# Prologue order, tokens normalised on ScalarE, keys taken in two parts, and the maxima of the next batch one step earlier in a fused attention block

## The chip, the cores and the metric

The kernel runs on one core of a Trainium2 chip. The core has a matrix engine (TensorE, PE in the profile), a vector engine (VectorE, DVE), a scalar engine (ScalarE, ACT), GpSimd (POOL) and SyncE (SP), which here only issues transfers (DMAs); ScalarE issues a few as well. The metric is the device time of one execution in microseconds (us), the median of several runs. TensorE's clock has two levels, 1.2 and 2.4 GHz; a view of the trace gives the granted clock as a share of the upper one.

## The reference, cut to what matters

Sixteen batch elements (B = 16) of 64 query tokens of width 128 attend to a context of 1601 rows, then to each other, then pass through a small mixture of experts. The change touches only the first block:

```python
def heads(x, W, b):                     # N_HEAD = 16, D_K = 8
    y = x @ W + b
    return y.reshape(B, -1, N_HEAD, D_K).transpose(0, 2, 1, 3)
q = heads(query, Wq, bq)                # query = layernorm(x), 16 x 64 tokens
k = heads(key_, Wk, bk)                 # key_ = value = context, 16 x 1601 rows
v = heads(value, Wv, bv)
scores = jnp.einsum('bhqd,bhkd->bhqk', q, k) / scale
scores = jnp.where(m > 0, scores, jnp.asarray(-10000.0, scores.dtype))
attn = jax.nn.softmax(scores, axis=-1)
x = jnp.einsum('bhqk,bhkd->bhqd', attn, v)
```

The 16 x 64 tokens are normalised (mean and variance over the 128 features) before the queries are computed.

## The kernel before

`cross_attention` handles one batch element after another (`b`), with work for `b + 1` and `b + 2` woven in. The instruction order of each engine is written out by hand, with semaphores between the engines. Per batch element:

- **T** (`turn_context`): TensorE turns the context tiles (13 tiles of 128 rows, the last of 65) into a 1024-column PSUM buffer `wide`; ScalarE copies them to `context_T`. Half 0 is tiles 0 to 7, half 1 the rest.
- **K** (`keys`): TensorE multiplies by `w_k`; ScalarE writes the rounded sum `keys_hi` (`key_hi`, L403), VectorE the remainder `keys_lo` (`key_lo`, L764), and SyncE moves 32-partition slices of both into `key_stack` (`relocate`, L251, 12 transfers a half).
- **V** (`values`): TensorE multiplies by `w_v`, ScalarE copies.
- **First pass** (`fill`, L576, and `unit`, L776): 26 blocks of scores in `scores_rows` (three buffers), which VectorE reduces to a maximum per query. `find_max` turns these into negated maxima (the last of its steps is L798), `max_rows` (L584, L585) turns them with TensorE, `copy_max` copies them (L803, L804), and `send_negmax` (L269) moves them by DMA into two rows of `q_pass`.
- **Second pass** (`scores`, L592): 13 tiles of scores less the maxima in `wide`, `exp` on ScalarE (L430), `pv` on TensorE (L625) into `out_acc`.

There are two `wide` buffers. T, K, V, the query matmuls (Q) and the 13 tiles take turns on them in a fixed order, `wide_uses`; a use waits until the use two places before it has been read (`await_turn`). While batch `b` is in its second pass, the first pass of `b + 1` runs in the same loop: `FILL_PLAN` says how many blocks go where in the six steps `i`, and `STEPS` which of T, K, V of a later batch follows each step. After step 4 all 26 blocks of `b + 1` have been issued, and step 5 holds tiles 10, 11 and 12, `max_rows(b + 1)` and V half 0 of `b + 2`.

Ahead of the loop stands a prologue. TensorE starts with idle matmuls on a block of ones (L642), turns the first 128 tokens, then runs T, Q, K and V of batch 0, then the 26 blocks of batch 0 with T and K of batch 1, the other 896 tokens (`turn_tokens(1)`, L516) and their four query matmuls (`query(1)` to `query(4)`, L532) in between. ScalarE rounds the queries of each group into `q_roles` and writes a full copy into `qfull` (two buffers), from which GpSimd computes the remainder (`query_lo`, L345). GpSimd also makes the mask terms (`marks`, L334) and spreads queries over head rows (`spread`, L325).

## Time and profile before

| | us |
|---|---|
| median of 3 runs | 722.57 |
| lowest and highest | 720.89, 723.73 |
| profiled execution | 720.34 |
| its span (first to last instruction) | 718.6 |
| TensorE busy | 660.1 (92%) |
| VectorE busy | 413.8 (58%) |
| ScalarE busy | 399.0 (56%) |
| GpSimd busy | 234.8 (33%) |

The rows of the profile give, for each group of instructions, where it stands in the span, how long it took, and in brackets how long the engine had been idle before it and which engine, line or DMA ended that. The end of a matmul is modelled, so the start of the next instruction tells more than the end of the last. Where a row says "x16" and the program issues 8 matmuls, each was recorded as two passes.

### The profile page before, as it was taken

Reading aid. Unit: us, or ns where it says so; the run is one execution under the profiler, and the core shown is the slowest. Engines: PE = TensorE matmul, PEld = TensorE weight load, DVE = VectorE, ACT = ScalarE, POOL = GpSimd, SP = SyncE. Lnnn points to the kernel's source line nnn. Section 1 sums busy time; section 2 is a strip of 40 time slices with the busy share of each in tenths; the row PEclk is TensorE's granted clock in tenths of the full one; section 3 lists DMA queues with packets and bytes.
Section 4 is the critical chain, followed back from the end, with each engine's and each line's share of the span. In section 5 each row is a group of like instructions: output and inputs, shape, how many; then the busy total and the mean of one; then the engine's idle time right before and its main releaser. Section 6 shows DMA issues by size and latency. Waiting matters only on the chain. (4 is left out here: it accounts for less than half of the span.)

```text
span 718.6 us, 17181 instructions
## 1 busy us (share of the span) xinstructions
PE 660.1 (92%) x6569; PEld 512.7 (71%) x6569; DVE 413.8 (58%) x1492; ACT 399.0 (56%) x539; POOL 234.8 (33%) x209
## 2 busy tenths in 40 slices
PE   8776999999999999999999999999887877999997
PEld 4545677777767767677786777767755565899987
DVE  4863766667666676756767567676418366321212
ACT  2462675665756657566665665656552573535250
POOL 3573334253332633336233352432016042112110
PEclk9995999999999999999999999999887898999999
DMA  8763465556565565755557555553312000011011
GB/s 164 186 153 80 112 150 126 142 127 153 140 136 142 122 148 124 162 143 115 136 130 166 142 117 131 136 115 73 87 52 62 1 1 16 1 47 43 29 44 31
DMA packets 61188, 75.22 MB, mean 105 GB/s; under 512 B 9480, under 2 KB 45568, under 8 KB 61088
## 3 DMA queue, kind: packets, MB, share of 16 engines
q1 hardware_dynamic: 59264, 72.68, 42.5%
q8 instruction: 74, 1.21, 0.7%
q10 hardware_dynamic: 1824, 1.12, 0.7%
q14 instruction: 26, 0.21, 0.1%
HBM read 33.59 MB, written 0.52 MB: 47 GB/s over the span
## 5 line engine op out<-in xcount | busy, mean ns | idle before, releaser
L776 DVE CUSTOM_DVE_ANT_0 masked_scores_junk<-scores_rows,mark_pass 128x512 bf16<-128x512 f32 (+1 forms) x512 | 267.2, 572 | 149.8 <-PE scores_rows L576 148.1
L430 ACT ACTIVATE probs<-wide 128x1024 f32<-128x1024 f32 (+1 forms) x208 | 210.1, 1021 | 155.2 <-PE wide L592 155.2
L576 PE MATMUL scores_rows<-key_stack,q_pass 96*128 96x512 f32 (+1 forms) x512 | 165.7, 411 | 5.5 <-DMA key_stack<-keys_lo 2.4
L592 PE MATMUL wide<-q_pass,key_stack 98*128 98x256 f32 (+1 forms) x832 | 142.5, 298 | 18.7 <-DVE keys_lo L764 9.5
L592 PEld LDWEIGHTS wide<-q_pass,key_stack 98*128 98x128 f32 (+1 forms) x832 | 118.5, 189 | 48.2 <-issue 43.2
L334 POOL TENSOR_SCALAR mark_pass<-mask_raw 128x1601 bf16<-128x1601 int32 x15 | 84.3, 5618 | 193.0 <-DMA mask_raw<-in_mask_BxSxS_if 160.7
L625 PE MATMUL out_acc<-probs,values 128*32 128x128 f32 (+1 forms) x3328 | 115.8, 278 | 0.3 <-ACT probs L430 0.3
L325 POOL TENSOR_TENSOR q_pass<-q_roles,constants 96x256 fp32r<-96x256 f32 x128 | 75.0, 613 | 100.4 <-PE wide L592 89.5
L576 PEld LDWEIGHTS scores_rows<-key_stack,q_pass 96*128 96x128 f32 x512 | 81.8, 193 | 33.3 <-DVE chunk_max L776 15.9
L625 PEld LDWEIGHTS out_acc<-probs,values 128*32 128x32 f32 (+1 forms) x3328 | 84.6, 110 | 29.2 <-issue 24.5
L1412 ACT ACTIVATE hidden<-moe_bank,b_cols 128x512 f32<-128x512 f32 x64 | 41.0, 689 | 50.0 <-PE moe_bank L1448 49.0
L1548 DVE SCALAR_TENSOR_TENSOR x_tokens<-moe_bank,gates,x_tokens 128x128 f32<-128x128 f32 x64 | 18.0, 344 | 71.9 <-PE moe_bank L1459 71.9
L561 PE MATMUL wide<-w_v,context_T 128*128 128x128 f32 (+1 forms) x416 | 55.4, 286 | 4.1 <-ACTq L451 2.3
L1459 PEld LDWEIGHTS moe_bank<-w,hidden 128*128 128x128 f32 x512 | 58.2, 192 | 0.5
L1459 PE MATMUL moe_bank<-w,hidden 128*128 128x128 f32 x512 | 58.3, 275 | 0.0
L561 PEld LDWEIGHTS wide<-w_v,context_T 128*128 128x128 f32 (+1 forms) x416 | 50.1, 194 | 8.1 <-ACT probs L430 4.7
L553 PE MATMUL wide<-context_T,w_k 128*128 128x512 f32 (+1 forms) x128 | 51.0, 520 | 1.1 <-DVE keys_lo L764 1.1
L403 ACT ACTIVATE keys_hi<-wide,b_k 128x1024 fp32r<-128x1024 f32 (+1 forms) x32 | 29.7, 928 | 30.6 <-PE wide L553 27.9
L776 DVE DVE_READ_ACCUMULATOR2_ANT chunk_max<- 128x1 f32 x512 | 42.3, 83 | 0.0
L764 DVE SCALAR_TENSOR_TENSOR keys_lo<-wide,b_k,keys_hi 128x1024 fp32r<-128x1024 f32 (+1 forms) x32 | 33.7, 1052 | 4.7 <-ACT keys_hi L403 4.7
L553 PEld LDWEIGHTS wide<-context_T,w_k 128*128 128x128 f32 x128 | 22.1, 192 | 17.4 <-issue 15.6
L394 ACT ACTIVATE context_T<-wide 128x1024 f32<-128x1024 f32 (+1 forms) x32 | 26.7, 834 | 13.4 <-PE wide L542 12.9
(173 smaller groups left out, 608.2 us busy)
## 6 DMA issues: line engine op xcount, KB each, us to landing
key_stack<-keys_hi SPq DMA_DIRECT2D x124, 128.0 KB, 2.4
mask_raw<-in_mask_BxSxS_if SPq DMA_DIRECT2D x32, 400.2 KB, 6.6
key_stack<-keys_hi SPq DMA_DIRECT2D x128, 72.1 KB, 2.1
context<-in_ctx SPq DMA_DIRECT2D x16, 512.0 KB, 5.0
key_stack<-keys_lo SPq DMA_DIRECT2D x64, 128.0 KB, 2.6
key_stack<-keys_lo SPq DMA_DIRECT2D x64, 72.1 KB, 2.1
context<-in_ctx SPq DMA_DIRECT2D x16, 256.0 KB
w<-in_L_ffn_w SPq DMA_DIRECT2D x16, 256.0 KB, 3.0
```

What stands on the lines that cost most here:

```text
L325: op = pool.tensor_tensor(out[:, :, h, :], qr[0:KS, :, b * SQ:(b + 1) * SQ], bd[:, h:h + 1].unsqueeze(1).to_broadcast([KS, NG, SQ]), ALU.mult)
L334: pool.tensor_scalar(a1[b % 2][:, :], mraw[:, :], 0, MARK, ALU.is_le, ALU.mult).then_inc(mark_ready, 1)
L430: nc.scalar.activation(probs[0:r, n % 3, :], bank(use)[0:r, :], ACT.Exp).then_inc(read_of(use), 1)
L553: last = nc.tensor.matmul(bank(use)[:, a - lo:z - lo], wk[:, :], ctxT[:, a:z], start=True, stop=True)
L561: last = nc.tensor.matmul(bank(use)[0:r, P * j:P * j + P], ctxT[:, P * t:P * t + r], wv[:, :], start=True, stop=True)
L576: last = nc.tensor.matmul(s1[n % 3][:, w * i:w * i + w], q1[b % 2][0:KS, P * j:P * j + P], kst[b % 2][0:KS, j // 2, 512 * c:512 * c + w], ...
L592: last = nc.tensor.matmul(s2[0:r, 256 * g:256 * g + 256], kst[b % 2][p0:p1, g, P * t:P * t + r], q2[b % 2][p0:p1, 256 * g:256 * g + 256], ...
L625: last = nc.tensor.matmul(po[32 * c:32 * c + 32, P * half:P * half + P], vx[0:r, b % 2, t, 32 * j:32 * j + 32], probs[0:r, (NT * b + t) % ...
L764: nc.vector.scalar_tensor_tensor(out=st_lo[:, lo:hi], in0=bank(use)[:, 0:hi - lo], scalar=bk[:, 0:1], in1=st_hi[:, lo:hi].bitcast(F32), op ...
L776: op = nc.vector.tensor_tensor_reduce(out=sjunk[:, n % 3, at:at + w], in0=s1[n % 3][:, at:at + w], in1=a1[b % 2][:, 512 * c:512 * c + w], ...
L1412: nc.scalar.activation(hT[:, par, c, 512 * th:512 * th + 512], ps[(k + 2) % 4][:, :], ACT.Relu, bias=col).then_inc(h_copied, 1)
L1459: last = nc.tensor.matmul(ps[6 + g][:, P * (n % 4):P * (n % 4) + P], hT[:, par, c, P * n:P * n + P], w2[:, par, c, :], start=(c == 0), sto ...
```

## The change

It has these parts.

1. **Idle matmuls:** three in place of six.
2. **First transfers:** the first 128 tokens, the query biases and the other tokens are loaded from SyncE's queue in place of ScalarE's; the other tokens now come after the mask of batch 0.
3. **Order on VectorE:** the constants `mark_rhs` (three instructions) are made after the first tokens are turned, in place of before they are normalised.
4. **Later tokens:** the other 896 tokens are normalised by ScalarE, as `rstd * x + shift`, where VectorE computes `shift = -mean * rstd`; before, VectorE did it with seven instructions.
5. **Keys in two parts:** `keys_hi` and `keys_lo` of half 0 are written 512 columns at a time. ScalarE may start on the first 512 when the first matmul is done (`keys_begun`).
6. **Mask of batch 1** is loaded before half 1 of the keys of batch 0 is moved.
7. **Queries:** V half 0 of batch 1 moves ahead of the four query matmuls, `max_rows(0)` goes between the third and the fourth, and `qfull` has four buffers, so that ScalarE no longer waits for GpSimd.
8. **Maxima by one DMA** in place of two.
9. **Step 5:** `pv` of tile 9 moves from ahead of `max_rows(b + 1)` to behind the scores of tile 12.

The diff, cut to its core:

```diff
-    uses += [("T", 1, 0), ("K", 1, 0), ("T", 1, 1), ("K", 1, 1), ("turn", 1)]
+    uses += [("T", 1, 0), ("K", 1, 0), ("T", 1, 1), ("K", 1, 1), ("turn", 1), ("V", 1, 0)]
     uses += [("Q", 1 + g) for g in range(NG)]
-    uses += [("V", 1, 0)]
...
-                sp.wait_ge(khi_ready, 2 * b + half + 1)
+                sp.wait_ge(khi_ready, 3 * b + 2 + half)
...
-                for r in range(2):
-                    sp.dma_start(q2[b % 2][KS + r:KS + r + 1, :].rearrange("p (k c) -> p k c", c=P).bitcast(F32),
-                                 mrow[NJ * r:NJ * r + NJ, b % 2, :]).then_inc(negmax_landed, 16)
-
+                sp.dma_start(q2[b % 2][KS:KS + 2, :].rearrange("r (k c) -> r k c", c=P).bitcast(F32),
+                             mrow[:, b % 2, :]).then_inc(negmax_landed, 16)
+
+            sp.dma_start(xall[:, 0, :], x_rows[0:P, :]).then_inc(x_landed[0], 16)
             sp.dma_start(cst[:, :], io["constants"]).then_inc(const_landed, 16)
...
             load_mask(0)
+            sp.dma_start(xall[:, 1:NTT, :], x_rows[P:TOK, :].rearrange("(t p) d -> p t d", p=P)).then_inc(x_landed[1], 16)
...
+            load_mask(1)
             relocate_half(0, 1)
-            load_mask(1)
...
+                for part, (lo, hi) in enumerate(KEY_PARTS[half]):
+                    if half == 0 and part == 0:
+                        act.wait_ge(keys_begun, b + 1)
+                    else:
+                        await_filled(act, use)
+                    at = lo - HALF[half][0]
+                    nc.scalar.activation(st_hi[:, lo:hi], bank(use)[:, at:at + hi - lo], ACT.Identity, bias=bk[:, 0:1]).then_inc(khi_ready, 1)
...
-                    if g >= 2:
-                        act.wait_ge(qlo_ready, g - 1)
...
+            act.wait_ge(shift_ready, 1)
+            for n in range(1, NTT):
+                nc.scalar.activation(xn[:, n, :], xall[:, n, :], ACT.Identity, bias=shift[:, n:n + 1], scale=rstd[:, n:n + 1]).then_inc(xn1_ready, 1)
...
-            for _ in range(6):
+            for _ in range(3):
                 nc.tensor.matmul(s1[0][:, :], many[:, 0:P], many[:, 0:512], start=True, stop=True)
...
-            for g in range(NG):
-                query(1 + g)
-                first_fills(2)
             values(1, 0)
-            first_fills(1)
+            first_fills(2)
+            query(1)
+            first_fills(3)
+            query(2)
+            first_fills(4)
+            query(3)
             max_rows(0)
+            query(4)
...
                     if i > 0:
                         pv(b, 2 * i - 2)
+                    if 0 < i < 5:
                         pv(b, 2 * i - 1)
...
                         scores(b, NT - 1, masked)
+                        pv(b, NT - 4)
                         pv(b, NT - 3)
```

**TensorE, end of the prologue, before**, from the other tokens on (L516). `q_pass_0` is the first pass's operand, so `scores_rows` rows are its blocks, eight small ones (128x66) among them; `w_q_roles` rows are a query matmul, `w_v` rows V half 0 of batch 1, and `neg_max_hi_lo` is `max_rows(0)`:

```order
L516 MATMUL wide<-constants,x_normed 128x128 x7
L576 MATMUL scores_rows<-key_stack,q_pass_0 128x512 x2
L532 MATMUL wide<-probs,w_q_roles 96x512
L532 MATMUL wide<-probs,w_q_roles 96x384
...
L576 MATMUL scores_rows<-key_stack,q_pass_0 128x66 x4
L561 MATMUL wide<-w_v,context_T 128x128 x8
L576 MATMUL scores_rows<-key_stack,q_pass_0 128x66 x4
L584 MATMUL scores_rows<-constants,neg_max_hi_lo 16x128
L585 MATMUL scores_rows<-ones,mark_sum 1x1
```

The same place after the change:

```order
L573 MATMUL wide<-w_v,context_T 128x128 x8
L588 MATMUL scores_rows<-key_stack,q_pass_0 128x512 x2
L542 MATMUL wide<-probs,w_q_roles 96x512
L542 MATMUL wide<-probs,w_q_roles 96x384
L588 MATMUL scores_rows<-key_stack,q_pass_0 128x512 x3
...
L588 MATMUL scores_rows<-key_stack,q_pass_0 128x66 x8
L542 MATMUL wide<-probs,w_q_roles 96x512
L542 MATMUL wide<-probs,w_q_roles 96x384
L596 MATMUL scores_rows<-constants,neg_max_hi_lo 16x128
L597 MATMUL scores_rows<-ones,mark_sum 1x1
```

V has moved ahead of the queries, all 26 blocks stand ahead of the third query, and the fourth query matmul follows `max_rows(0)`.

**TensorE, step 5 of a batch, before** (`out_acc` rows are `pv`, 8 matmuls a tile; the rows with `mark_rhs` and the branch rows belong to the branch for masked scores, which is not taken here, and stand for tile 11):

```order
L625 MATMUL out_acc<-probs,values 32x128 x16
L584 MATMUL scores_rows<-constants,neg_max_hi_lo 16x128
L585 MATMUL scores_rows<-ones,mark_sum 1x1
...
L592 MATMUL wide<-q_pass_0,key_stack 65x256 x4
L614 UNCONDITIONAL_BRANCH
L625 MATMUL out_acc<-probs,values 32x128 x8
L561 MATMUL wide<-w_v,context_T 128x128 x8
```

and after:

```order
L637 MATMUL out_acc<-probs,values 32x128 x8
L596 MATMUL scores_rows<-constants,neg_max_hi_lo 16x128
L597 MATMUL scores_rows<-ones,mark_sum 1x1
...
L604 MATMUL wide<-q_pass_0,key_stack 65x256 x4
L626 UNCONDITIONAL_BRANCH
L637 MATMUL out_acc<-probs,values 32x128 x16
L573 MATMUL wide<-w_v,context_T 128x128 x8
```

One tile's `pv` has moved from ahead of `max_rows` to behind tile 12.

## Rows read from the trace of the kernel before

**Rows 1.** Busy time by stage: core's PE, PEld, DVE, ACT, POOL; granted clock; DMA share, GB/s.

```profile
62.30:70.00 7.70, 7.64 (x28) 6.58 (x29) 3.43 (x11) 2.80 (x4) 0.00 (x0) 0.50 0.49 116
90.00:484.80 394.80, 380.37 (x4452) 291.83 (x4451) 264.93 (x979) 251.89 (x287) 151.87 (x130) 1.00 0.58 137
517.50:524.50 7.00, 7.00 (x83) 5.99 (x80) 0.42 (x1) 3.84 (x4) 0.00 (x0) 0.53 0.98 269
```

**Rows 2.** Timeline, start to first block: start, duration, engine, line [idle before <-releaser].

```profile
1.80 10.60 PE L642 MATMUL scores_rows<-q_pass 8*128 8x512 f32 x12 [1.80 <-DVE q_pass L812]
12.33 0.47 PE L516 MATMUL wide<-constants,x_normed 128*128 128x128 f32 x1
18.91 2.98 SPq L251 DMA_DIRECT2D key_stack<-keys_hi  x4
21.94 3.16 SPq L251 DMA_DIRECT2D key_stack<-keys_lo  x4
28.03 0.94 PE L576 MATMUL scores_rows<-key_stack,q_pass 96*128 96x512 f32 x3 [2.36 <-DMA key_stack<-keys_lo]
```

**Rows 3.** Timeline, other tokens to the first tile of the second pass.

```profile
39.60 0.93 PE L516 MATMUL wide<-constants,x_normed 128*128 128x128 f32 x7
41.63 1.72 PE L532 MATMUL wide<-probs,w_q_roles 128*96 128x512 f32 x4 [0.42 <-ACT probs L456]
49.05 8.17 POOL L345 TENSOR_TENSOR q_roles<-outs,q_roles 32x896 f32<-32x896 f32 x4
52.25 3.14 PE L561 MATMUL wide<-w_v,context_T 128*128 128x128 f32 x16 [2.27 <-ACTq L451]
58.58 0.38 PE L584 MATMUL scores_rows<-constants,neg_max_hi_lo 128*16 128x128 f32 x1 [2.50 <-DVE neg_max_hi_lo L798]
59.49 1.37 SPq L269 DMA_DIRECT2D q_pass<-neg_max_rows  x2
62.31 1.22 PE L592 MATMUL wide<-q_pass,key_stack 98*128 98x256 f32 x4 [3.23 <-DMA q_pass<-neg_max_rows]
```

**Rows 4.** Busy time by stage again, for the DMAs ahead of the first block.

```profile
7.00:19.00 12.00, 11.07 (x32) 6.13 (x31) 3.82 (x15) 3.26 (x6) 1.22 (x4) 1.00 1.08 191
```

**Rows 5.** One tile's instructions: count, duration in ns (min/median/max), first and last start.

```profile
L816 DVE TENSOR_SCALAR mark_rhs<-constants x3: 385/745/3591, 3.5 to 7.4; 64x512 bf16<-64x512 f32 x3
```

**Rows 6.** The page, costliest groups: busy us, mean ns of one | idle before, releaser.

```profile
L776 DVE CUSTOM_DVE_ANT_0 masked_scores_junk<-scores_rows,mark_pass 128x512 bf16<-128x512 f32 (+1 forms) x512 | 267.2, 572 | 149.8 <-PE scores_rows L576 148.1
L430 ACT ACTIVATE probs<-wide 128x1024 f32<-128x1024 f32 (+1 forms) x208 | 210.1, 1021 | 155.2 <-PE wide L592 155.2
```

**Rows 7.** Timeline, step 5 of one batch.

```profile
121.06 1.08 PE L625 MATMUL out_acc<-probs,values 128*32 128x128 f32 x32
121.41 0.82 DVE L764 SCALAR_TENSOR_TENSOR keys_lo<-wide,b_k,keys_hi 128x577 fp32r<-128x577 f32 x1
122.07 0.28 PE L584 MATMUL scores_rows<-constants,neg_max_hi_lo 128*16 128x128 f32 x1
122.54 1.21 PE L592 MATMUL wide<-q_pass,key_stack 98*128 98x256 f32 x8
123.68 0.65 PE L625 MATMUL out_acc<-probs,values 128*32 128x128 f32 x16
124.40 2.05 PE L561 MATMUL wide<-w_v,context_T 128*128 128x128 f32 x16
126.20 0.73 PE L592 MATMUL wide<-q_pass,key_stack 98*128 98x256 f32 x4
```

**Rows 8.** Waits from 90 to 484.8: in total, times, longest.

```profile
PE wide L592 <- DVE keys_lo L764: 8.1, 13, 0.7
```

**Rows 9.** Timeline: keys of half 0 in a batch, and the last two batches' border.

```profile
292.89 1.28 DVE L764 SCALAR_TENSOR_TENSOR keys_lo<-wide,b_k,keys_hi 128x1024 fp32r<-128x1024 f32 x1 [0.22 <-ACT keys_hi L403]
307.93 0.74 PE L592 MATMUL wide<-q_pass,key_stack 98*128 98x256 f32 x4 [0.33 <-DMA q_pass<-neg_max_rows]
515.68 0.74 PE L592 MATMUL wide<-q_pass,key_stack 98*128 98x256 f32 x4 [1.48 <-DMA q_pass<-neg_max_rows]
```

More of the change, by code:

```diff
@@ L276, in _ @@
             sp.dma_start(bk[:, :], io["bk"].rearrange("(p a) -> p a", a=1)).then_inc(wk_landed, 16)
+            with nc.allow_non_contiguous_dma(reason="a bias of 128 values"):
+                for r in range(3):
+                    sp.dma_start(bqr[32 * r:32 * r + 32, :], io["bq"].rearrange("(g c) -> c g", c=32)).then_inc(bq_landed, 16)
             sp.dma_start(ctxb[:, 0, 2, :, :],
@@ L374, in _ @@
         def _(act):
-            act.dma_start(xall[:, 0, :], x_rows[0:P, :]).then_inc(x_landed[0], 16)
             act.dma_start(wq[:, :], io["Wq"]).then_inc(wq_landed, 16)
-            with nc.allow_non_contiguous_dma(reason="a bias of 128 values"):
-                for r in range(3):
-                    act.dma_start(bqr[32 * r:32 * r + 32, :], io["bq"].rearrange("(g c) -> c g", c=32)).then_inc(bq_landed, 16)
-            act.dma_start(xall[:, 1:NTT, :], x_rows[P:TOK, :].rearrange("(t p) d -> p t d", p=P)).then_inc(x_landed[1], 16)
             act.wait_ge(many_ready, 1)
@@ L477, in _ @@
             copy_xnT()
+            copy_values(1, 0)
             mark_sum(0)
@@ L480, in _ @@
                 query_hi(1 + g)
-            copy_values(1, 0)
             def step(b, i):
@@ L553, in keys @@
                     last = nc.tensor.matmul(bank(use)[:, a - lo:z - lo], wk[:, :], ctxT[:, a:z], start=True, stop=True)
+                    if a == 0:
+                        last.then_inc(keys_begun, 1)
                 last.then_inc(wide_filled, 1)
@@ L761, in key_lo @@
                 use = ("K", b, half)
-                lo, hi = HALF[half]
-                dve.wait_ge(khi_ready, 2 * b + half + 1)
-                nc.vector.scalar_tensor_tensor(out=st_lo[:, lo:hi], in0=bank(use)[:, 0:hi - lo], scalar=bk[:, 0:1],
-                                               in1=st_hi[:, lo:hi].bitcast(F32), op0=ALU.add, op1=ALU.subtract).then_inc(read_of(use), 1)
+                for part, (lo, hi) in enumerate(KEY_PARTS[half]):
+                    dve.wait_ge(khi_ready, 3 * b + 2 * half + part + 1)
+                    at = lo - HALF[half][0]
+                    op = nc.vector.scalar_tensor_tensor(out=st_lo[:, lo:hi], in0=bank(use)[:, at:at + hi - lo], scalar=bk[:, 0:1],
+                                                        in1=st_hi[:, lo:hi].bitcast(F32), op0=ALU.add, op1=ALU.subtract)
+                op.then_inc(read_of(use), 1)
             def unit(b, f):
@@ L813, in _ @@
             token_stats(0, range(1))
-            dve.wait_ge(const_landed, 16)
-            for f, w in enumerate((1.0, -1.0, MARK_TO_MASKED)):
-                nc.vector.tensor_scalar(mrhs[:, f, :, :], ident[0:SQ, 0:SQ].unsqueeze(1).to_broadcast([SQ, 8, SQ]), w, None, ALU.mult)
-            token_norm(0, range(1))
+            token_norm()
             dve.wait_ge(wq_landed, 16)
@@ L823, in _ @@
             copy_xnT()
+            dve.wait_ge(const_landed, 16)
+            for f, w in enumerate((1.0, -1.0, MARK_TO_MASKED)):
+                nc.vector.tensor_scalar(mrhs[:, f, :, :], ident[0:SQ, 0:SQ].unsqueeze(1).to_broadcast([SQ, 8, SQ]), w, None, ALU.mult)
             dve.wait_ge(bq_landed, 48)
@@ L832, in _ @@
             key_lo(0, 1)
-            token_norm(1, range(1, NTT))
+            token_shift()
             for f in range(FILLS):
```

44 lines of the change are left out of this document (26 added, 18 removed).

## Prediction, before any run of the changed kernel

> **What bounds the kernel now.** I read the busy times by stage first. From 90 to 484.8, thirteen periods of the batch loop, TensorE is busy 380.4 of 394.8 us at a granted clock of 1.00 [rows 1]: it is the bound, and the edits inside a batch can win at most the 14 us it idles. From 62.3 to 70.0 and from 517.5 to 524.5 it is busy all the time, but at the lower level, 1.2 GHz [rows 1]: time lost to earlier idling. The timeline of the start comes next: TensorE's first 10.6 us go to idle matmuls, the first tokens are turned at 12.33, and the first block of scores starts at 28.03, when the last slice of the keys has landed [rows 2]. Then the stretch from the other tokens (39.60) to the first tile of the second pass (62.31): 22.71 us, in which TensorE waits 2.27 us for ScalarE (which itself waits for GpSimd's `query_lo`, 8.17 us for four), 2.50 us for VectorE's maxima and 3.23 us for their DMA [rows 3]. Most of the change works on these two stretches. Behind 536 nothing changes.
>
> **Idle matmuls and first tokens.** Six idle matmuls are twelve passes in 10.60 us, 0.86 us each [rows 2]. A pass of the same 512 columns takes 0.43 us at 41.63 (four in 1.72) [rows 3], so the idle ones ran at 1.2 GHz to the end, although the view's column reads 1.00 there. Three fewer take away six passes, 5.1 us: they end at 6.9. The tokens must be ready by then. Before, their normalisation stood behind `mark_rhs`, one of whose three instructions took 3.59 us where another took 0.39 [rows 5]; that row stretches beside GpSimd's clearing of the value buffer. Now it stands ahead, and `mark_rhs` is covered by the turning and the first query matmul. I put the first tokens at 7.2 in place of 12.33, and the keys of batch 0 five microseconds earlier, at about 13.9 in place of 18.9.
>
> The Trainium skill (TensorE: Matmul & The Clock Gate, What's actually happening) says that the default state is throttled and activity releases the throttle. By it 10.6 us of matmuls would have released it, the shorter row would too, and T, Q and K of batch 0 would run at 2.4 GHz: some 2.5 us less than I forecast. The trace disagrees: 12 passes at 0.86 us. The skill (SBUF — State Buffer, Who interferes with whom) also says of the port pair that VectorE and GpSimd share that whoever issues first has it and the other fully blocks. The 3.59 us row agrees. By it the normalisation, moved to about 4.2, may be held until GpSimd's second clearing ends near 7.2, and the first tokens come 0.6 us later.
>
> **From there to the first block.** SyncE needs 2.98 us to issue four slices of `keys_hi` and 3.16 us for four of `keys_lo`, and the last lands 2.9 us behind (21.94 + 3.16 to 28.03) [rows 2]. Behind keys at 13.9 it would be free at about 14.3, since five more transfers now stand in its queue: 14.3 + 3.0 + 3.2 + 2.9 gives 23.4. But from 7 to 19 the DMA engines are full (share 1.08) at 191 GB/s [rows 4], and what must have landed before the first block (0.5 MB of tokens, 0.8 of context each for batches 0 and 1, 0.8 of mask, 1.5 of key slices, 0.3 of weights and the rest, 4.7 MB) takes 24.6 us at that rate. I take 24.0: minus 4.0 us. The ends are 22.5 and 28.0, the latter if the DMAs are the whole bound. TensorE now idles longer between V and the first block (2.36 us before [rows 2]), so more of the blocks run at 1.2 GHz: plus 0.7, between 0 and 1.5. The normalisation on ScalarE costs nothing: seven small instructions in that idle stretch, beside waiting SyncE. Moving the mask ahead of the second half of the keys costs SyncE two issues (about 1.2 us) and delays those slices; the blocks that need them come only after fifteen others, so I cost it at nothing, and at 1 us if that cover fails.
>
> **From the other tokens to the second pass.** Count from 39.60 as 0. V of batch 1 takes the place of the first query matmul, at 2.0 (41.63 [rows 3]; the same buffer is awaited), and lasts 1.8 (124.40 to 126.20 [rows 7]). Nine blocks are left. At about 0.6 us each on VectorE (0.57 and a short read [rows 6]) they need 5.4 us, and the queries that stand among them (1.26 us each: four passes less the overlap [rows 3]) starve VectorE for about 1.6: the last block is reduced at 10.8. From the last block to `max_rows` it was 2.5 us [rows 3]; with the group before it still in VectorE's queue, `max_rows` comes at 12.7. From there to the first tile it was 3.73 us (58.58 to 62.31), of which the second DMA's issue is 0.69 (half of 1.37) [rows 3], now gone: 12.7 + 3.0 = 15.7. The fourth query (14.5 at its end) fits in. ScalarE has the values, the mask sum and eight copies of about 1.02 us [rows 6]; its last ends near 15.2, and that is the buffer of the second tile. So 22.7 becomes 15.7: minus 7.0. The ends: minus 3.0, if only the 2.27 us wait and one DMA issue go, and minus 8.5, if VectorE never starves.
>
> **The clock behind it.** Before the second pass TensorE had idled in four pieces, and worked at 1.2 GHz to 70.0: 7.64 us busy [rows 1], half of which would be saved at the upper level. I take minus 3.5 of that 3.8; the other end is 0. For it speaks that only idle pieces of 1 to 1.5 us are left.
>
> **Keys in two parts, in the loop.** TensorE waits 8.1 us in 13 periods for `keys_lo` [rows 8]. The cause is ScalarE's and VectorE's two 1024-column instructions in a row. But in the period shown VectorE was held only 0.22 us by ScalarE [rows 9]; before that it was reducing a block. From 1.28 us for 1024 columns [rows 9] and 0.82 for 577 [rows 7] an instruction has 0.23 us of fixed time, and two in a row cost 0.14 more than one. So 0.22 less 0.14: minus 0.08 a batch, 1.1 in 14. The ends are 0 and the whole 0.62 each.
>
> **`pv` of tile 9, in the loop.** In [rows 7] `max_rows` starts at 122.07 and tile 11 at 122.54. Tile 11 uses the buffer of K half 1, which `keys_lo` has read at 122.23 (121.41 + 0.82), and it starts 0.31 later. That instruction stands behind the same chain of maxima and isn't moved. So `pv` of tile 9 (0.51, half of 121.06 to 122.07) leaves a place in which TensorE now waits for VectorE, and stands behind tile 12, where it takes time. Step by step from 121.06: before, 1.01 + 0.47 + 1.14 + 0.72 + 1.80 = 5.14; now tile 11 still at 1.48, then 1.14, two `pv` 1.01 (the 0.72 held 0.21 of waiting for the exponential of tile 11, covered now), V 1.80: 5.43. That is **plus 0.29** a batch. The earlier maxima matter only where the DMA was last: in two of the 13 periods, as at 307.93 [rows 9], about 0.6 us more was spent, and there the result is minus 0.3. 12 x 0.29 - 2 x 0.3 = plus 2.9. With the keys: plus 1.8 for the loop; ends minus 6 and plus 5. ScalarE's exponential of tile 12 now waits for `pv` of tile 9, about 0.2 us, inside slack.
>
> **The last border.** There is no V, and the tile waited 1.48 us for the DMA [rows 9]: half a microsecond of `pv` moves into it and 0.69 of issue goes, minus 0.7. If the clock then stays up, TensorE doesn't spend 517.5 to 524.5 at a granted 0.53 [rows 1]: half of 7.0 at most, 2.3 by my count since ScalarE's exponentials (1.02 us each [rows 6]) are then nearly the bound. Minus 3.0 together, minus 0.7 at the other end.
>
> **The sum.** -4.0 + 0.7 - 7.0 - 3.5 + 1.8 - 3.0 = -15.0. The profiled execution's span of 718.6 becomes 703.6, its 720.34 us 705.3; the median of the runs is 2.2 above that execution, so 722.57 becomes **707.6 us**.
>
> **The rivals.**
> - *The clock stays low.* The idle pieces that remain (about 2.4 us around `max_rows`, 1.4 at the last border) are enough. For it: the clock fell before on pieces of 1.5 to 2.4 us [rows 3, 9]. 707.6 + 3.5 + 2.3 = 713.4. Chance 0.16.
> - *The DMAs bound the start.* The first block stays near 28, plus 3.3: 710.9. For it: share 1.08 [rows 4]. Against it: the share from 5 to 7 was low, and no new bytes are moved. 0.12.
> - *The keys' wait goes whole.* If the earlier ScalarE part lets VectorE read the keys ahead of the block, 14 x 0.54 = 7.6 more: 700.0. 0.12.
> - *The change does little of what it says:* first block at 28, the middle stretch only 2.3 shorter, the clock low twice: 707.6 + 3.3 + 4.7 + 5.8 = 721.4, no change. 0.06.
> - *Slower.* ScalarE becomes late at every border: the exponential of tile 12 behind `pv` of tile 9, then the mask sum, the copy of V and the next batch's first exponential, on which TensorE's next T, K or V waits. At 1.4 us a batch, 14 batches cost 19.6: 727.2. It decides from 1.1 us a batch. Against it: I count 0.2 us and over 0.5 us of slack. 0.04.
> - *Idle matmuls do raise the clock*, in other executions than the one recorded: T, Q and K of batch 0 run at 2.4 GHz. Six passes of 512 columns' worth (8 + 8 short ones and 4 long) at 0.43 in place of 0.86 us are minus 2.5: 705.1. It is what the page on the clock in the Trainium skill, cited above, would give. 0.04.
>
> **How the numbers follow.** The forecast has 0.46, with its own range 704 to 711.5. The range 702 to 715 leaves out 721.4, 727.2 and two thirds of the case at 700: 0.18. A measurement can tell 0.5%, 3.6 us. Faster by more: 0.46 + 0.16 + 0.12 + 0.12 + 0.04 = 0.90; no change 0.06; slower 0.04.
>
> **What would show it.** First tokens turned near 7.2; first block near 24; 15.7 us from the other tokens to the first tile; granted clock 1.00 in the 8 us behind it; in a period, tile 11 still 0.31 behind `keys_lo` with TensorE idle before it, and the period 0.2 longer; the wait for `keys_lo` of half 0 near 0.55. I am wrong if `keys_lo` of half 1 moves with the maxima, or if the first block doesn't move with the keys.

## Result, and the profile after

| us | before | after |
|---|---|---|
| median (lowest to highest) | 721.73 (720.83 to 723.73) | 715.24 (713.13 to 716.02), 4 runs |
| profiled execution, its span | 720.34, 718.6 | 713.13, 711.3 |

The kernel before has one run more here than in the table ahead of the prediction. The ratio is 0.9904, with a 95% interval of 0.9874 to 0.9933: faster by 6.5 us, where 15 had been forecast. The time lies just above the range of 702 to 715. The sign was right, the size was not. Cut at the same points of the program, the two spans differ so (the last two cuts are the first tile of the last batch, and the first bias matmul behind the cross attention):

| stretch | before | after | difference | forecast |
|---|---|---|---|---|
| start to first block | 28.03 | 27.70 | -0.33 | -4.0 |
| to the other tokens | 11.57 | 12.90 | +1.33 | +0.7 |
| to the first tile of the second pass | 22.71 | 16.41 | -6.30 | -7.0 |
| period of batch 0 | 33.61 | 32.36 | -1.25 | -3.5 |
| 13 periods | 394.29 | 395.95 | +1.66 | +1.8 |
| border to the last batch | 25.47 | 24.92 | -0.55 | -0.7 |
| last batch | 22.91 | 21.80 | -1.11 | -2.3 |
| the rest | 180.01 | 179.26 | -0.75 | 0 |

The sum is -7.3, the forecast -15.0. The first row alone is 3.7 of the 7.7 missing.

The start in the timeline of the changed kernel, answering to [rows 2, 5] (start, duration, engine, line, idle before and what ended it):

```profile
1.80 5.48 PE L654 MATMUL scores_rows<-q_pass 8*128 8x512 f32 x6 [1.80 <-DVE q_pass L836]
4.22 2.84 DVE L755 TENSOR_SCALAR x_normed<-x_tokens,ln_mean_var,ln_rstd 128x128 f32<-128x128 f32 x1
7.21 0.47 PE L526 MATMUL wide<-constants,x_normed 128*128 128x128 f32 x1
13.85 2.50 SPq L255 DMA_DIRECT2D key_stack<-keys_hi  x4
16.40 2.56 SPq L255 DMA_DIRECT2D key_stack<-keys_lo  x4
27.70 1.62 PE L588 MATMUL scores_rows<-key_stack,q_pass 96*128 96x512 f32 x3 [7.25 <-DMA key_stack<-keys_lo]
```

Tokens at 7.21 and key slices from 13.85 are where the prediction put them. The normalisation took 2.84 us beside GpSimd's second clearing of the value buffer (4.02 to 6.98), where it took 0.35 before, but the idle matmuls covered it. The last slice was issued by 18.96 and landed 8.7 us later; before, it was 2.9. TensorE idles 7.25 us in place of 2.36. The busy times by stage say what the DMAs did meanwhile (columns as in [rows 1, 4]):

```profile
7.00:14.00 7.00, 6.31 (x24) 4.64 (x24) 3.55 (x15) 3.52 (x7) 0.75 (x3) 1.00 1.08 229
14.00:17.00 3.00, 2.19 (x14) 1.55 (x13) 3.00 (x7) 0.65 (x1) 3.00 (x5) 1.00 1.21 66
17.00:22.00 5.00, 2.78 (x23) 2.35 (x21) 4.65 (x14) 4.33 (x8) 5.00 (x8) 0.98 1.14 235
22.00:30.00 8.00, 2.31 (x8) 1.94 (x9) 1.39 (x5) 2.55 (x7) 0.83 (x2) 0.50 1.03 244
```

From 14 to 17 the DMA engines are full (share 1.21) and move 66 GB/s, against 229 to 244 around it. Something slow is in the queues in that stretch, and it isn't the number of bytes. From 22 to 30 the granted clock is 0.50.

The middle stretch, answering to [rows 3]:

```profile
40.60 1.70 PE L526 MATMUL wide<-constants,x_normed 128*128 128x128 f32 x7
49.24 4.11 POOL L353 TENSOR_TENSOR q_roles<-outs,q_roles 32x896 f32<-32x896 f32 x2 [8.42 <-ACT outs L453]
51.98 1.40 DVE L820 TENSOR_SCALAR neg_max<-row_max,max_floor 128x8 f32<-128x8 f32 x1
53.84 0.28 PE L596 MATMUL scores_rows<-constants,neg_max_hi_lo 128*16 128x128 f32 x1 [1.84 <-DVE neg_max_hi_lo L822]
57.01 0.74 PE L604 MATMUL wide<-q_pass,key_stack 98*128 98x256 f32 x4 [1.09 <-DMA q_pass<-neg_max_rows]
```

The wait of 2.27 us for ScalarE is gone. `max_rows` comes 13.24 behind the other tokens, where 12.7 was forecast. `neg_max`, an instruction on 8 columns, took 1.40 us, and it ended (53.38) with GpSimd's second `query_lo` (53.35).

The clock behind it, and in the last batch, answering to [rows 1]:

```profile
59.20:62.80 3.60, 3.60 (x17) 3.50 (x17) 1.46 (x6) 1.44 (x2) 3.25 (x5) 0.53 0.51 123
62.80:70.00 7.20, 7.08 (x94) 5.49 (x94) 6.18 (x19) 4.32 (x6) 0.00 (x0) 1.00 0.78 201
512.20:519.20 7.00, 6.13 (x96) 4.74 (x99) 0.28 (x1) 4.46 (x5) 0.00 (x0) 1.00 0.93 256
```

Behind the first tile the low level lasts 3.6 us (59.2 to 62.8), where it was 7.7, and it is gone in the last batch. There TensorE is no longer busy all the time (6.13 of 7.00), so less is won than half.

In the loop, the waits from 89 to 484.8, and step 5 of a batch, answering to [rows 7, 8]:

```profile
PE wide L604 <- DVE keys_lo L787: 12.8, 24, 0.7
```

```profile
114.80 0.82 DVE L787 SCALAR_TENSOR_TENSOR keys_lo<-wide,b_k,keys_hi 128x577 fp32r<-128x577 f32 x1
114.96 0.28 PE L596 MATMUL scores_rows<-constants,neg_max_hi_lo 128*16 128x128 f32 x1
116.04 1.21 PE L604 MATMUL wide<-q_pass,key_stack 98*128 98x256 f32 x8 [0.68 <-DVE keys_lo L787]
117.17 1.08 PE L637 MATMUL out_acc<-probs,values 128*32 128x128 f32 x32
```

TensorE now waits for `keys_lo` twice a batch, 24 times in 13 periods for 13. The new wait stands ahead of tile 11, 0.57 to 0.68 us, because `keys_lo` of half 1 hasn't moved and the `pv` that stood there has.

### The profile page after: what moved, and what is told of

Its sections match the earlier page's. It is cut to its first block and busy times, and to the rows that moved or that the text cites. A ratio compares the mean times of both kernels' runs of the same rounds, so it can differ in the third digit from the quotient of the medians.

```text
span 711.3 us, 17186 instructions
## 1 busy us (share of the span) xinstructions
PE 649.0 (91%) x6563; PEld 507.4 (71%) x6563; DVE 411.2 (58%) x1502; ACT 408.1 (57%) x562; POOL 234.6 (33%) x209
## 3 DMA queue, kind: packets, MB, share of 16 engines
q8 instruction: 74, 1.21, 0.7%
## 5 line engine op out<-in xcount | busy, mean ns | idle before, releaser
L604 PE MATMUL wide<-q_pass,key_stack 98*128 98x256 f32 (+1 forms) x832 | 140.1, 294 | 18.6 <-DVE keys_lo L787 14.5
L604 PEld LDWEIGHTS wide<-q_pass,key_stack 98*128 98x128 f32 (+1 forms) x832 | 116.1, 185 | 47.8 <-issue 42.7
L409 ACT ACTIVATE keys_hi<-wide,b_k 128x512 fp32r<-128x512 f32 (+1 forms) x48 | 33.8, 705 | 22.1 <-PE wide L563 20.4
L787 DVE SCALAR_TENSOR_TENSOR keys_lo<-wide,b_k,keys_hi 128x512 fp32r<-128x512 f32 (+1 forms) x48 | 35.6, 769 | 1.6 <-ACT keys_hi L409 0.6
```

What stands on the lines that cost most here:

```text
L604: last = nc.tensor.matmul(s2[0:r, 256 * g:256 * g + 256], kst[b % 2][p0:p1, g, P * t:P * t + r], q2[b % 2][p0:p1, 256 * g:256 * g + 256], ...
L787: op = nc.vector.scalar_tensor_tensor(out=st_lo[:, lo:hi], in0=bank(use)[:, at:at + hi - lo], scalar=bk[:, 0:1], in1=st_hi[:, lo:hi].bitca ...
```

## Experiments

Ratios are to the kernel before, which ran beside each group on the same chip. The groups are r0 to e4, e5 to e8, e9 to e11, and e12 alone; medians of different groups are best compared by their ratios. The positions are from each run's one profiled execution, the mean period from the 13 of the loop. That execution was the slowest of its kernel for e4, e6, e11 and e12 and the fastest for e5, e9 and the changed kernel of the section above, so positions and medians don't always agree.

| run | median | ratio (95%) | first block | other tokens | first tile | mean period | bias matmul |
|---|---|---|---|---|---|---|---|
| r0_after (the change) | 714.94 | 0.991 (0.989 to 0.993) | 28.50 | 41.39 | 57.57 | 30.42 | 531.55 |
| e1_idle6 | 713.87 | 0.988 (0.985 to 0.991) | 27.87 | 40.75 | 56.94 | 30.46 | 531.29 |
| e2_ones_late | 712.33 | 0.987 (0.985 to 0.989) | 26.01 | 38.71 | 54.91 | 30.47 | 530.98 |
| e4_pv_back | 708.91 | 0.983 (0.981 to 0.986) | 28.36 | | 57.34 | 30.12 | 528.54 |
| e5_keys_one | 715.45 | 0.992 (0.990 to 0.994) | 28.20 | 40.62 | 56.82 | 30.65 | 532.89 |
| e6_neg_two | 716.36 | 0.993 (0.990 to 0.995) | 28.83 | 42.47 | 58.89 | 30.51 | 536.43 |
| e7_rows96 | 714.97 | 0.991 (0.988 to 0.994) | 28.07 | 41.22 | 57.45 | 30.45 | 531.71 |
| e8_best | 705.64 | 0.978 (0.975 to 0.981) | 24.98 | 38.52 | 54.47 | 30.11 | 525.62 |
| e9_bridge | 707.41 | 0.982 (0.980 to 0.983) | 25.24 | 36.74 | 53.07 | 30.12 | 522.70 |
| e10_pool_wait | 705.83 | 0.978 (0.976 to 0.981) | 25.14 | 38.25 | 53.24 | 30.14 | 522.63 |
| e11_ctx1 | 704.26 | 0.977 (0.975 to 0.979) | 22.13 | 34.77 | 53.04 | 30.11 | 524.41 |
| e12_all | 704.63 | 0.975 (0.972 to 0.978) | 22.66 | 35.71 | 52.30 | 30.12 | 522.57 |

### What holds the first block

**r0_after** is the changed kernel again, beside which the runs of its group were compared.

> The changed kernel again, on the same chip as the three below, as the yardstick for them. Expected: about 7 us under the kernel before (the profiled pair differed by 7.3 us in the span), first block at 27.7, period 30.4 to 30.5 us.

**e1_idle6**: six idle matmuls again.

```diff
-            for _ in range(3):
+            for _ in range(6):
                 nc.tensor.matmul(s1[0][:, :], many[:, 0:P], many[:, 0:512], start=True, stop=True)
```

> The changed kernel with six idle matmuls again in place of three. Theory A, the transfers ahead of the key slices in SyncE's queue bound the first block: the first tokens are turned 5.1 us later (12.3), but the first block stays at 27.7 to 28.5, and the time rises by 0 to 1 us. Theory B, the work on TensorE bounds it: first block near 32.8, time plus 5.

Everything up to the key slices came 5.1 us later (tokens at 12.33, slices from 19.01), and the first block came no later:

```profile
27.87 1.62 PE L588 MATMUL scores_rows<-key_stack,q_pass 96*128 96x512 f32 x3 [2.29 <-DMA key_stack<-keys_lo]
```

So removing three idle matmuls won nothing that these runs can tell (713.87 and 714.94, intervals overlapping): the DMAs were the bound already.

**e2_ones_late**: the changed kernel fills four rows of `key_stack` with ones by four transfers early in SyncE's queue. Each writes 25.6 KB into a single partition. They are issued behind the slices here, and TensorE's wait for them moves from ahead of the first block to ahead of the second pass.

```diff
-            sp.wait_ge(many_ready, 1)
-            for k in range(2):
-                for r in range(2):
...
             relocate(0, 0, 1)
+            sp.wait_ge(many_ready, 1)
+            for k in range(2):
+                for r in range(2):
...
-            pe.wait_ge(ones_landed, 64)
...
             query(4)
 
+            pe.wait_ge(ones_landed, 64)
```

> The changed kernel with the four transfers that write a row of ones into the key stacks moved behind the first key slices. Only the second pass needs them. Theory A1, these four are what is slow: each writes 25.6 KB into one partition, and the DMA engines read as full at 50 to 90 GB/s from 14 to 17 us. Then that stretch runs at 200 GB/s or more, the first block comes at 24 to 25 and the time falls by 2.5 to 4 us. Theory A2, the bytes ahead of the keys bound it (0.1 MB less of 4.7): first block at 27.2, time minus 0.5.

The first block comes at 26.01, 2.5 us earlier, and the median falls by 2.6. The same three microseconds, for the changed kernel run beside it and then for this one:

```profile
14.00:17.00 3.00, 2.18 (x14) 1.55 (x13) 3.00 (x8) 0.65 (x1) 3.00 (x5) 1.00 1.17 52
```

```profile
14.00:17.00 3.00, 2.18 (x14) 1.55 (x13) 3.00 (x7) 0.65 (x1) 3.00 (x5) 1.00 1.22 279
```

52 GB/s becomes 279 at the same full share. The four transfers were what filled the engines. That TensorE's wait for them moved as well isn't the reason: in the changed kernel GpSimd runs eight instructions of `spread` in a row from 18.23 to 22.83, and waits for the same four transfers ahead of the fifth. So they had landed by 20.5, and the first block came at 27.70. In e2 this `spread` waits 6.1 us for them.

**e11_ctx1** (based on e8_best, below): the context of batch 1 is loaded behind those slices, too.

```diff
-            load_ctx(1)
...
             relocate(0, 0, 1)
+            load_ctx(1)
```

> Edit against e8_best: the context of batch 1 (0.8 MB) is loaded behind the first half's key slices in place of ahead of them, and so ahead of the row-of-ones transfers. Theory 1 (once the slow transfers are out of the way, the first block is bound by the bytes ahead of it): the slices land 2 to 3 us earlier, first block at 22 to 23 in place of 24.98, but turn_context(1) behind three blocks then waits for its data to about 26; the time from start to other tokens (38.52) falls by 0 to 1.5 us, whole time 703.5 to 706. Rival A (the slices take their time whatever else is in the queues: many packets of their own): first block stays at 24.5 to 25. Rival B (the context comes so late that TensorE loses more than it wins): other tokens at 39.5 or later, 706.5 or more.

```profile
22.13 0.94 PE L588 MATMUL scores_rows<-key_stack,q_pass 96*128 96x512 f32 x3 [2.02 <-DMA key_stack<-keys_lo]
23.79 1.91 PE L552 MATMUL wide<-constants,context 128*128 128x128 f32 x8 [0.72 <-DMA context<-in_ctx]
36.94 0.50 PE L588 MATMUL scores_rows<-key_stack,q_pass 96*128 96x512 f32 x1 [1.01 <-DMA key_stack<-keys_lo]
38.57 2.05 PE L573 MATMUL wide<-w_v,context_T 128*128 128x128 f32 x16 [1.13 <-DVE keys_lo L785]
```

Another 2.9 us, the 0.8 MB of context taken from ahead of the slices: with the slow transfers gone it is bytes. The other tokens come 3.75 us earlier, but the slices of the second half still land at 36.9, and two new waits (1.01 and 1.13) leave 1.4 us at the first tile.

### What the edits in the loop cost

**e4_pv_back**: `pv` of tile 9 ahead of `max_rows` again, all else as changed.

```diff
-                    if 0 < i < 5:
                         pv(b, 2 * i - 1)
...
-                        pv(b, NT - 4)
```

> The changed kernel with pv of tile 9 put back ahead of the maxima. My step said that its move costs 0.29 us a batch, since tile 11 waits for keys_lo of half 1 either way: tile 11 waits for nothing but 0.1 us, the period falls from 30.46 to about 30.2, the last border rises by 0.5, and the time falls by 3 us. Rival: moved maxima do help elsewhere, and putting it back costs time: period 30.5 or more, time plus 0 to 3 us.

The mean period falls from 30.42 to 30.12: -0.30, where the prediction had +0.29 for the opposite. The wait for `keys_lo` (between 90 and 480) goes back from 12.5 us in 24 waits to:

```profile
PE wide L604 <- DVE keys_lo L785: 5.3, 12, 0.6
```

By medians this kernel is 6.0 us faster than the changed one. Start to bias matmul it is 3.0: 3.9 are won in the 13 periods, and the last batch gives 1.4 back (23.15 us for 21.77), since there the clock fell again, as before the change:

```profile
505.40:512.00 6.60, 6.60 (x76) 5.47 (x76) 0.42 (x1) 2.96 (x3) 0.00 (x0) 0.50 1.10 298
```

In e8_best, with the same order, it stayed up in the profiled execution (last batch 21.14 us). The rest of the 6.0 isn't in the profiled pair, whose execution of e4_pv_back was the slowest of its five.

**e5_keys_one**: keys of half 0 in one part.

```diff
-KEY_PARTS = [[(0, 512), (512, 1024)], [(1024, SK)]]
+KEY_PARTS = [[(0, 1024)], [(1024, SK)]]
```

> The changed kernel with the keys of half 0 taken in one part again (ScalarE and VectorE, 1024 columns). My step: the two parts win 0.08 us a batch, so the period rises from 30.4 to 30.5 and the time by 1 us. Rival, by the period of the run with pv put back (30.1 against 30.3 of the kernel before): the parts win about 0.2 us a batch, the wait for keys_lo of half 0 goes from 0.41 back to 0.6 us, period 30.6, time plus 3 us.

The mean period rises from 30.42 to 30.65. So two parts win 0.23 a batch, where 0.08 was forecast. The keys of half 0 on VectorE, in two parts (the profiled changed kernel) and in one (this run):

```profile
104.74 1.40 DVE L787 SCALAR_TENSOR_TENSOR keys_lo<-wide,b_k,keys_hi 128x512 fp32r<-128x512 f32 x2
```

```profile
103.61 1.28 DVE L784 SCALAR_TENSOR_TENSOR keys_lo<-wide,b_k,keys_hi 128x1024 fp32r<-128x1024 f32 x1 [0.28 <-ACT keys_hi L406]
```

The price of the second instruction is 0.12 (0.14 in the forecast). What it buys is larger: from the end of VectorE's instruction before, `keys_lo` starts at once in place of 0.28 us later. In the period shown that makes 0.16 of the 0.23; the rest isn't traced. In time the two kernels can't be told apart (715.45 and 714.94).

**e6_neg_two**: the maxima by two DMAs again.

```diff
-                sp.dma_start(q2[b % 2][KS:KS + 2, :].rearrange("r (k c) -> r k c", c=P).bitcast(F32),
-                             mrow[:, b % 2, :]).then_inc(negmax_landed, 16)
+                for r in range(2):
+                    sp.dma_start(q2[b % 2][KS + r:KS + r + 1, :].rearrange("p (k c) -> p k c", c=P).bitcast(F32),
+                                 mrow[NJ * r:NJ * r + NJ, b % 2, :]).then_inc(negmax_landed, 16)
```

> The changed kernel with the maxima sent by two transfers again. My step: only the places where the transfer came last feel it, the start of the second pass (plus 0.7) and the last border (plus 0.7, and more if the clock falls there, up to plus 3): time plus 1.4 to 4 us, period unchanged. Rival: the loop needs it too, period plus 0.1 or more.

```profile
55.27 0.28 PE L597 MATMUL scores_rows<-constants,neg_max_hi_lo 128*16 128x128 f32 x1 [1.89 <-DVE neg_max_hi_lo L823]
58.89 1.22 PE L605 MATMUL wide<-q_pass,key_stack 98*128 98x256 f32 x4 [0.66 <-DMA q_pass<-neg_max_rows]
```

From `max_rows` to the first tile it is 3.62 us, 3.17 with one DMA (53.84 to 57.01). The border to the last batch is 25.47 for 24.92. One DMA is worth about 0.5 us at each of the two borders (0.69 in the forecast), and at most 0.09 a period inside (30.51 for 30.42). In time it isn't shown: 716.36 and 714.94, with overlapping intervals. The rest of what the table shows (bias matmul 4.9 us later) lies in stretches ahead of `max_rows` (1.1) and in the period of batch 0 (33.57 for 31.83), this being the slowest execution of its six.

**e8_best**: e2_ones_late and e4_pv_back together.

> The changed kernel with two edits of the runs before together: the rows of ones written behind the first key slices, and pv of tile 9 put back. If they are independent (2.6 and 6.0 us under the changed kernel on the first chip), 8 to 9 us under it: about 706, first block at 26, period 30.1. Rival: both move the same idle time, and together they give less than 6.

705.64 us, 9.3 below the changed kernel's 714.94 (by the ratios, 0.978 and 0.991, it is 9.4). The two gains, 2.6 and 6.0, add up to 8.6: they are independent within the intervals.

### What the clock and GpSimd cost

**e7_rows96**: the three idle matmuls on 96 rows of ones in place of 8.

```diff
+        many96 = q1[1][0:KS, 0:NG * SKP // 8].bitcast(F32)
...
-                nc.tensor.matmul(s1[0][:, :], many[:, 0:P], many[:, 0:512], start=True, stop=True)
+                nc.tensor.matmul(s1[0][:, :], many96[:, 0:P], many96[:, 0:512], start=True, stop=True)
```

> The changed kernel with the three idle matmuls on 96 rows of ones in place of 8. Theory: the idle matmuls on 8 rows do not raise TensorE's clock (all of them and the matmuls behind them to about 12 us have the duration of 1.2 GHz), those on 96 rows do: the last of them, or the transposes and query matmuls behind, have half the duration, 0.21 in place of 0.42 us, and K of batch 0 ends 2 us earlier; the first block doesn't move, being bound by transfers, and the time stays within 1 us. Rival: any matmul counts alike, and no duration changes.

```profile
1.81 5.49 PE L655 MATMUL scores_rows<-q_pass 96*128 96x512 f32 x6 [1.81 <-DVE q_pass L837]
7.44 1.91 PE L553 MATMUL wide<-constants,context 128*128 128x128 f32 x8
```

5.49 us for six passes, and eight turns in 1.91 us, the figures of the changed kernel (5.48, and 1.91 in r0_after); the eight turns take 1.04 us at the upper level (e9, below). The few rows weren't the reason.

**e9_bridge** (on e8_best): five idle matmuls of `w_k` and real data between V and the first block.

```diff
             values(0, 1)
+            for _ in range(5):
+                nc.tensor.matmul(s1[0][:, :], wk[:, :], ctxT[:, 0:512], start=True, stop=True)
             pe.wait_ge(ones_ready, 2)
```

> Edit against the faster version e8_best (row-of-ones transfers issued behind the first half's key slices, pv of tile 9 back ahead of the maxima): five more idle matmuls on the full array (w_k by the first 512 columns of context_T, results not used) between V half 1 of batch 0 and the first block, about 0.86 us each, 4.3 us in all, into the 4.42 us that TensorE idles there. In e8_best the granted clock is 0.50 from 22 to 28 and the three blocks and eight turns behind the wait run at the lower level. Theory 1 (TensorE's clock fell because it idled, and full-size matmuls hold it): clock 1.00 from 22 to 30, first block still near 25.0, first block to other tokens 13.5 becomes about 11.8, whole time 1.5 to 2 us less, about 704. Rival A (idle matmuls do nothing for the clock, as those at the start did nothing on 8 or on 96 rows): clock 0.50 from 22 to 28 again, same time as e8_best within 1 us. Rival B (they end late and delay the first block): first block at 25.5 or later, nothing won.

Timeline, then the stage from 22 to 30, first of e8_best and then of this kernel:

```profile
20.26 4.46 PE L667 MATMUL scores_rows<-context_T,w_k 128*128 128x512 f32 x10
25.24 0.94 PE L588 MATMUL scores_rows<-key_stack,q_pass 96*128 96x512 f32 x3 [0.52 <-DMA key_stack<-keys_lo]
26.02 1.04 PE L552 MATMUL wide<-constants,context 128*128 128x128 f32 x8
```

```profile
22.00:30.00 8.00, 4.83 (x16) 3.70 (x17) 3.16 (x11) 3.44 (x8) 2.33 (x4) 0.58 0.92 175
```

```profile
22.00:30.00 8.00, 7.36 (x26) 3.76 (x25) 3.75 (x12) 4.01 (x9) 2.61 (x5) 1.00 0.95 187
```

The clock stays at the upper level, the eight turns take 1.04 us in place of 1.91, and first block to other tokens is 11.50 us in place of 13.54. In the trace that is 2.0 us won, of which 1.4 are left at the first tile (the maxima's DMA is waited for 1.11 us in place of 0.42), and the bias matmul comes 2.9 us earlier. About 704 was expected; the median is 707.41, above that of e8_best, and the profiled execution was the fastest of the four (704.61). So the effect on the clock is shown, and a gain in time isn't; the section on the hardware says how much the time behind the bias matmul moves about.

**e10_pool_wait** (on e8_best): GpSimd's second to fourth `query_lo` wait for the maxima of batch 0.

```diff
             for g in range(NG):
+                if g == 1:
+                    pool.wait_ge(negmax_ready, 1)
                 query_lo(g)
```

> Edit against e8_best: GpSimd starts the second to fourth query_lo only when the maxima of batch 0 are done (negmax_ready). In e8_best the instruction that makes neg_max (128x8, otherwise 0.23 us) took 1.42 us and ended in the same 0.05 us as GpSimd's second query_lo; in the changed kernel 1.40 us, likewise. Theory 1 (GpSimd's long instruction holds VectorE's small one): neg_max takes 0.23 us, max_rows starts 1.2 us earlier behind the third query (near 50.1 for 51.3), the idle time ahead of it falls from 1.86 to about 0.7 us, the first tile comes about 1.2 us earlier, and the granted clock behind it may stay at 1.00, which would give another 2 to 3 us; whole time 702 to 704.5. Rival A (the instruction took 1.42 us for a cause of its own, a wait on a semaphore or the first use of an operation): unchanged. Rival B (GpSimd's remaining query_lo and its spread for batch 2 come late and TensorE waits for them in batch 1): q_pass waits appear near 85, nothing won.

```profile
49.44 0.23 DVE L820 TENSOR_SCALAR neg_max<-row_max,max_floor 128x8 f32<-128x8 f32 x1
50.13 0.28 PE L598 MATMUL scores_rows<-constants,neg_max_hi_lo 128*16 128x128 f32 x1 [0.67 <-DVE neg_max_hi_lo L822]
50.16 6.27 POOL L353 TENSOR_TENSOR q_roles<-outs,q_roles 32x896 f32<-32x896 f32 x3 [1.35 <-DVE neg_max_hi_lo L822]
```

`neg_max` takes 0.23 us in place of 1.42, and TensorE idles 0.67 in place of 1.86 ahead of `max_rows`. GpSimd's instruction held VectorE's for 1.2 us. The first tile comes 14.99 behind the other tokens, for 15.95 in e8_best. The granted clock behind it still fell, to 0.79 in the mean from 53.2 to 61.2, and the median of 705.83 lay above the 702 to 704.5 that were expected, level with e8_best.

**e12_all** (on e8_best): e10 and e11, two idle matmuls on real data ahead of the first block and one behind the fourth query, in the wait for the maxima's DMA.

> Edits against e8_best, together: the context of batch 1 behind the first half's key slices, GpSimd's second to fourth query_lo behind the maxima of batch 0, two full-array idle matmuls (1.7 us) between V and the first block, and one (0.86 us) behind the fourth query matmul, in the 1.04 us that TensorE then waits for the DMA of the maxima. Theory 1 (TensorE waits, in turn, for the bytes ahead of its key slices, for GpSimd's hold on VectorE, and loses clock to idling): first block near 22.2, granted clock 1.00 from 22 to 26; max_rows with 0.7 us of idle ahead; first tile near 51.5 (53.04 in the run with the late context, less 1.2 and some clock); clock 1.00 behind it, period 0 about 31 in place of 33.6; whole time 699 to 702. Rival A (the key slices of half 1 of batch 1's predecessor, which landed at 36.9 in that run, hold the middle stretch, so what is won at the start is lost there): first tile at 52 or later, whole time 703 to 705. Rival B (the clock falls behind the first tile all the same, since it fell in the run with the full-array matmuls at 55): period 0 at 32 or more, 701 to 703.

The eight microseconds from the first tile on, first of e8_best, then of this kernel:

```profile
54.50:62.50 8.00, 7.95 (x29) 6.81 (x29) 3.77 (x12) 4.40 (x6) 4.41 (x5) 0.50 0.49 119
```

```profile
52.30:60.30 8.00, 7.56 (x74) 6.13 (x75) 5.66 (x17) 5.28 (x7) 5.40 (x6) 1.00 0.44 105
```

TensorE does 74 matmuls in place of 29, and the period of batch 0 is 30.57 us in place of 33.63. The first tile of batch 1 is at 82.87 in place of 88.10, 5.2 us earlier. But then the low level fell into the last batch, where the changed kernel kept the upper one, and the bias matmul is only 3.1 us earlier:

```profile
499.40:506.00 6.60, 6.60 (x76) 5.36 (x76) 0.42 (x1) 2.96 (x3) 0.00 (x0) 0.51 1.10 302
```

The median of 704.63 lay above the 699 to 702 that were expected. It and the first tile (52.30) lie where rival A had put them, and its mechanism is in the trace as well: TensorE waits 0.53 us for a key slice at 37.40 and 1.13 for `keys_lo` at 39.03, so part of what the start won was lost there. The intervals of e8_best and e12_all overlap: both beat the two kernels of this case, and their order isn't shown.

## Why the prediction was wrong in size

**First block, -4.0 forecast, -0.33 found: the step that failed.** The steps ahead of it held: tokens at 7.21 for 7.2, slices from 13.85 for 13.9, SyncE free at 18.96. The failing step is "what must have landed (4.7 MB) takes 24.6 us at that rate". The rate of [rows 4] itself held: 191 GB/s from 7 to 19 before, 190 after. But it was applied from 0, and in the first 7 us the kernel before moved only 126 GB/s:

```profile
0.00:7.00 7.00, 5.20 (x6) 2.15 (x7) 4.65 (x6) 1.67 (x3) 6.41 (x8) 1.00 0.47 126
```

That is 0.9 MB. The other 3.8 MB take 20.0 us at 191 GB/s and have landed at 27.0, not at 24.6. By its own list and rates the DMAs allowed minus 1.0 and no more; and the 24.0 was taken below even the 24.6. The list leaves out, besides, what SyncE issues right behind the slices (the mask of batch 1, half 1 of the keys) and what shares the engines with them.

Why the rate was so low is the second half of the matter. In the list's "rest" stood four transfers of 25.6 KB, 2% of the bytes. The 52 to 66 GB/s at full share show what they cost. The trace of before shows it too, once [rows 4] is cut finer:

```profile
12.00:17.00 5.00, 5.00 (x21) 4.04 (x21) 0.46 (x2) 2.02 (x5) 0.00 (x0) 1.00 1.11 132
```

With the four moved behind the slices (e2), the same twelve microseconds that ran at 190 in the changed kernel run at 255:

```profile
7.00:19.00 12.00, 9.90 (x47) 7.40 (x46) 8.51 (x33) 5.56 (x11) 5.75 (x9) 1.00 1.13 190
```

```profile
7.00:19.00 12.00, 9.67 (x47) 7.35 (x46) 8.51 (x33) 5.45 (x11) 5.75 (x9) 1.00 1.09 255
```

The rival that the DMAs bound the start, given 0.12, was the right one. Undoing the cause gave 2.5 us (e2), and the bytes of the context 2.9 more (e11); with both gone the first block came at 22.13, where the sum of SyncE's issue times had put it at 23.4.

**Clock between first block and other tokens, +0.7 forecast, +1.33 found.** Right in kind and near the upper bound of 1.5; TensorE idles 7.25 us, and not the 3.6 that a first block at 24 would have made. Whether the longer idling is why isn't shown: in e8_best it idles 4.42 us and the stretch is 13.54. e9 measured what the low level costs there, 2.0 us; its 11.50 is close to the 11.57 of before.

**Other tokens to first tile, -7.0 forecast, -6.30 found.** The count was good to 0.7. What it lacked is the 1.17 us of `neg_max` (1.40 for 0.23) under GpSimd's `query_lo`; e10 took it away and won 1.0 in this stretch. Of this about 0.5 counts against the forecast, since the 2.5 us it had taken over from the trace of before already held two instructions of this chain at 0.46 and 0.53 us that take 0.17 each now; and `max_rows` came 0.54 later than forecast. The prediction had this mechanism from [rows 5] and applied it to the normalisation only.

**Clock behind it, -3.5 forecast, -1.25 found, mis-sized.** TensorE's busy time at the low level fell from 7.64 to 3.60 us. Half of the difference is 2.0; `pv` takes back 0.3 here as in every period, and 0.4 isn't traced. The rival "the clock stays low" was half true: the clock still fell behind idle pieces of 1.84 and 1.09 us. The term moves by itself: in r0_after, the same kernel, this period was 31.83 us, which is -1.78.

**The loop, +1.8 forecast, +1.66 found, its parts confirmed apart.** `pv` of tile 9 costs 0.30 a period (forecast 0.29, e4). Two parts win 0.23 (forecast 0.08, e5). Their price of 0.14 was right (0.12); the gain of 0.22 was 0.28 in the period shown for e5, and 0.07 isn't traced. `pv` and the two parts together are +0.07 a period, 0.9 in 13; the other 0.75 of the 1.66 isn't assigned. The 1.8 was counted for 14 batches, one of which is in the row above. So the total was close partly by luck.

**Last border and last batch, -0.7 and -2.3 forecast, -0.55 and -1.11 found.** The clock did stay up. It saved less than forecast; TensorE then idles 0.87 us of 7.00, which is part of it. Luck had a part in the clock too: with `pv` put back it stayed up in e8_best and fell in e4.

**The rest, 0 forecast, -0.75 found.** Nothing changed there, and it moves by itself: it was 182.3 in r0_after, the same kernel, for 179.3 here.

**The two places that drew on the Trainium skill.** That VectorE is held by GpSimd on their shared port pair (SBUF — State Buffer, Who interferes with whom) agreed twice, at 4.22 and at 51.98: both times VectorE's instruction ended within 0.1 us of GpSimd's, and the second cost 1.2 us. That activity releases the throttle (TensorE: Matmul & The Clock Gate, What's actually happening) didn't agree for idle matmuls on ones at the start, on 8 or 96 rows. Those on real data in e9 and e12 kept up a clock that was up already, which fits it. The 2.5 us of the rival that used it was too much: its 16 short passes and 4 long make eight of 512 columns and not six, but part of them ran faster already (1.91, 1.60 and 1.93 us from 12.60 on in the kernel before, for 1.04, 1.04 and 1.72 at the upper level), which leaves 1.6.

## What to carry to other kernels

Before dividing bytes by a rate, count from where the bytes begin to move, and test the sum on the kernel before. Where the DMA share is full, read the GB/s beside it in steps of two or three microseconds: here a stretch at full share and a quarter of the rate was four transfers into one partition each, and moving those behind the critical ones won what moving compute forward by 5 us had not. Before moving a step off the place where an engine waits, ask whether the wait has an owner that doesn't move; here `pv` filled a gap that stayed. When a wait between engines is removed, look at what the freed engine will now run beside, above all GpSimd beside a chain of small VectorE instructions.
